# Attention scores of the last four pipeline turns alternate between two PSUM banks

## What was changed

Two helpers pick the PSUM bank of a fill. In turns without `scan` (16 and 17) the odd fills of `scores` go to a second bank, `ring0` in turn 16 and `qb` in turn 17; in turns without `prep` (15 to 18) the odd fills of `head_scores` go to `pb`. With two banks a fill waits for the readout of the fill before the last one. Matmuls, reductions, exponentials and the order of instructions on every engine stay as they are.

```diff
--- before.py
+++ after.py
@@ -532,6 +532,14 @@
 
             return t.rearrange("p (c d) -> p c d", d=D)
 
+        def maxima_bank(f, scan, query):
+
+            return s0 if scan or f % 2 == 0 else ring0 if query else qb
+
+        def weights_bank(f, prep):
+
+            return wb if prep or f % 2 == 0 else pb
+
         def token_block(t, k, shift=0):
 
             return t[:, bass.ds(k + shift, 1), :].rearrange("p a t -> p (a t)")
@@ -641,7 +649,7 @@
                             if f >= RD:
                                 act.wait_ge(S["pv"], at_w("pv", (f - RD) // QUAD + 1))
                             act.wait_ge(S["st"], at_w("st", f + 1))
-                            nc.scalar.activation(PT[:, f % RD], wb[:].rearrange(two, t=T), ACT.Exp,
+                            nc.scalar.activation(PT[:, f % RD], weights_bank(f, prep)[:].rearrange(two, t=T), ACT.Exp,
                                                  bias=zero[:], scale=float(DK) ** -0.5).then_inc(S["pt"], 1)
 
                     def decay(g, j):
@@ -867,7 +875,7 @@
                         for f in range(first, last):
                             c, e, h = f // 8, f % 2, f // 2 % 4 * 2
                             dve.wait_ge(S["smax"], at_m("smax", f + 1))
-                            nc.vector.tensor_reduce(mx[:, c, e * HS + h:e * HS + h + 2], s0[:].rearrange("p (g m) -> p g m", m=T),
+                            nc.vector.tensor_reduce(mx[:, c, e * HS + h:e * HS + h + 2], maxima_bank(f, scan, query)[:].rearrange("p (g m) -> p g m", m=T),
                                                     AX.X, ALU.max).then_inc(S["mx"], 1)
 
                     if prep:
@@ -1076,11 +1084,15 @@
                                 if weigh:
                                     pe.wait_ge(S["mxp"], at_w("mxp"))
                                 pe.wait_ge(s_stack, stacked)
-                            if f >= 1:
+                            if f == 1 and not scan and not query:
+                                pe.wait_ge(S["vc"], at_m("vc"))
+                            if scan and f >= 1:
                                 pe.wait_ge(S["mx"], at_m("mx", f))
+                            elif f >= 2:
+                                pe.wait_ge(S["mx"], at_m("mx", f - 1))
                             rows = slice(64 * e, 64 * e + KR)
                             for n in range(2):
-                                ins = mm(s0[:, n * T:(n + 1) * T], stack[p][rows, 0, h + n, c * P:(c + 1) * P],
+                                ins = mm(maxima_bank(f, scan, query)[:, n * T:(n + 1) * T], stack[p][rows, 0, h + n, c * P:(c + 1) * P],
                                          stack[p][rows, 1, h + n, :], start=True, stop=True)
                             ins.then_inc(S["smax"], 1)
 
@@ -1089,11 +1101,15 @@
                         e, n = h % 2, h // 2
                         if h == 0:
                             pe.wait_ge(s_mrow, placed)
-                        else:
+                        elif prep:
                             pe.wait_ge(S["pt"], at_w("pt", h))
+                        elif h >= 2:
+                            pe.wait_ge(S["pt"], at_w("pt", h - 1))
+                        elif scan:
+                            pe.wait_ge(S["softp_a"], now("softp_a"))
                         rows = slice(64 * e, 64 * e + KR + 3)
                         for c in range(NC):
-                            ins = mm(wb[:, c * T:(c + 1) * T], stack[1 - p][rows, 1, n, c * P:(c + 1) * P],
+                            ins = mm(weights_bank(h, prep)[:, c * T:(c + 1) * T], stack[1 - p][rows, 1, n, c * P:(c + 1) * P],
                                      stack[1 - p][rows, 0, n, :], start=True, stop=True)
                         ins.then_inc(S["st"], 1)
```

## What the kernel has to compute

```python
h = layernorm(x) * (1 + ca) + sa
x = x + ga * ssm(h)                                  # scan over 256 tokens
h = layernorm(x) * (1 + cb) + sb
x = x + gb * ffn(h)

def ffn(x):
    x = x + msa(layernorm(x))
    return x + moe_mlp(layernorm(x))                 # one expert per token

def msa(x):                                          # per head, DK = 8
    attn = softmax(q @ k.T / sqrt(DK))               # 256 x 256 per head
    return (attn @ v) @ w_proj
```

## Where the time went without the edit

| | |
|---|---|
| median of 3 runs | 1398.2 us (1397.66 to 1402.95) |
| profiled execution: time / span | 1400.76 us / 1399.0 us |
| busy in the span | PE 1072.4 us (77%), DVE 994.0 us (71%), ACT 808.1 us (58%), GpSimd (POOL) 497.7 us (36%) |
| mean granted TensorE clock | 0.820 of full speed |
| maxima reduction, L870 | 256 times, 684 ns each |
| exponential, L644 | 256 times, 683 ns each |

### One profiled run, no edit

One profiled execution on the slowest core, in us unless ns is written; L12 is line 12 of the kernel. 1 busy time (PEld: TensorE's weight loads), 2 busy tenths in 40 slices (PEclk: granted clock), 3 DMA queues, 4 the chain that ended last, 5 costly groups with the idle time before them and its releaser, 6 DMA issues. The chain is left out here.

```text
span 1399.0 us, 17384 instructions
## 1 busy us (share of the span) xinstructions
PE 1072.4 (77%) x5052; PEld 554.7 (40%) x5053; DVE 994.0 (71%) x1373; ACT 808.1 (58%) x1527; POOL 497.7 (36%) x300
## 2 busy tenths in 40 slices
PE   1037667798988988898989897898887775754993
PEld 0024334344443434444444444343443332313991
DVE  2029889798989888898989898988888734303332
ACT  0045565676867777777777686767775442231440
POOL 2015474352434343343435343434333301601550
PEclk8558889698999889898989899989997855555995
DMA  9930000101000000001010100000000101101224
GB/s 254 112 1 1 0 23 1 23 1 24 4 21 10 14 18 5 23 1 23 0 23 0 23 4 19 9 14 18 5 23 1 24 0 33 45 1 28 67 60 126
DMA packets 71269, 37.86 MB, mean 27 GB/s; under 512 B 18098, under 2 KB 67778, under 8 KB 71234
## 3 DMA queue, kind: packets, MB, share of 16 engines
q1 hardware_dynamic: 68930, 32.69, 12.5%
q0 software_dynamic: 2304, 4.76, 1.0%
HBM read 12.27 MB, written 12.17 MB: 17 GB/s over the span
## 5 line engine op out<-in xcount | busy, mean ns | idle before, releaser
L586 POOL TENSOR_TENSOR H<-H,c_s 128x1024 f32<-128x1024 f32 x128 | 316.8, 2491 | 400.6 <-DVE H L858 400.6
L1064 PE MATMUL bank<-H,ident 128*128 128x512 f32 x512 | 286.4, 694 | 12.7 <-POOL H L586 12.7
L858 DVE TENSOR_TENSOR_SCAN H<-dA,H 128x2048 f32<-128x2048 f32 x64 | 283.7, 4433 | 0.2
L655 ACT ACTIVATE dA<-dt_s,zero,a_neg 128x255 f32<-128x255 f32 x512 | 260.2, 588 | 11.8 <-DVE dt_s L987 11.2
L644 ACT ACTIVATE PT<-bank,zero 128x512 f32<-128x512 f32 x256 | 174.9, 683 | 124.4 <-PE bank L1096 122.5
L870 DVE TENSOR_REDUCE mx<-bank 128x2 f32<-128x512 f32 x256 | 175.0, 684 | 74.3 <-PE bank L1083 71.0
L851 DVE TENSOR_TENSOR H<-u_s,bank 128x512 f32<-128x512 f32 x256 | 160.9, 678 | 12.0 <-PE bank L1064 7.8
L1096 PE MATMUL bank<-stack 51*128 51x256 bf16 x512 | 111.3, 302 | 57.4 <-ACT PT L644 45.5
L1064 PEld LDWEIGHTS bank<-H,ident 128*128 128x128 f32 x512 | 107.0, 224 | 121.7 <-issue 101.1
L1083 PE MATMUL bank<-stack 48*128 48x256 bf16 x512 | 109.0, 297 | 36.2 <-DVE mx L870 35.9
L1049 PE MATMUL bank<-bc,pick 96*128 96x256 bf16 x512 | 101.5, 288 | 31.2 <-DVE H L851 24.7
(11 more groups left out here) (223 smaller groups left out, 1500.9 us busy)
## 6 DMA issues: line engine op xcount, KB each, us to landing
stack<-qk_p SPq DMA_DIRECT2D x384, 32.0 KB
sorted_x<-xf_all SPq DMA_DIRECT2D x10, 512.0 KB
x_all<-in_x SPq DMA_DIRECT2D x1, 2048.0 KB
w<-in_w SPq DMA_DIRECT2D x1, 2048.0 KB
out<-y_s SPq DMA_DIRECT2D x16, 128.0 KB, 1.7
stack<-mx_p SPq DMA_DIRECT2D x96, 4.0 KB
dA<-sorted_x SPq DMA_DIRECT2D x20, 65.0 KB
H<-sorted_x SPq DMA_DIRECT2D x20, 65.0 KB, 1.9
```

Of the source, the lines that this page charges most:

```text
L586: tt(h, h, c.to_broadcast([P, NH, 2, T]), ALU.mult).then_inc(S["hc"], 1)
L655: last = nc.scalar.activation(dA[g % 2][:, j * U + n, 1:T], dt_u[:, j, 1:T], ACT.Exp, bias=zero[:], scale=a_neg[:, j, unit * U + n:unit * ...
L858: nc.vector.tensor_tensor_scan(flat, dA[g % 2][:].rearrange("p z t -> p (z t)"), flat, 0.0, ALU.mult, ALU.add).then_inc(S["scan"], 1)
L1064: last = mm(yb[:], ident[:], Hv[g % 2][:, :, n], start=g == 0 and n == 0, stop=g == NU - 1 and n == U - 1)
```

## Measured

The kernel now needs 1.5% less time.

The changed kernel takes 1377.9 us (median of 6 runs, 1377.22 to 1379.72). The kernel before took 1399.01 us over 6 runs that belong to the same comparison. The ratio is 0.9854, with a 95% interval from 0.9832 to 0.9876: 17.3 to 23.5 us faster. The profiled execution has a span of 1376.2 us, against 1399.0 us before.

What follows compares the result with a forecast made beforehand. In drained turns the chain of TensorE's fill and the other engine's readout of one score bank sets the time. Savings of 8.5, 6.5, 5 and 0.5 us sum to 20.5: 1398.2 - 20.5 = 1377.7, predicted 1378 us, range 1368 to 1387.

Steps and rivals of the forecast that it cites:

- Last turn: Turn 18: block period falls from 6.74 to 4.7 us, 2 us in each of three blocks, some 2.5 us ahead: 8.5 us.
- Turn 17: Both kinds of fill interleaved: block falls from 7.53 to about 5.5 us; three blocks and serial last maxima give 6.5 us.
- Turn 16: With early turn 17: TensorE idles 6.0 us for exponentials, 6.5 us for maxima; query-stage chain covers part, so 5 us.
- Turn 15: Turn bound by the scan on VectorE, so the change gives only 0.5 us.
- The way to the other side: Expert phase: earlier pipeline end keeps its granted clock at 0.50 longer, time ends near 1410 us; chance of slower 0.03.
- the sum of 20.5 us: Turns 15 to 18: total saving forecast, taken from 1398.2 us to give 1377.7 us.

## Review

### Why the prediction was right

The forecast was 1378 us, and 1377.9 us was measured. The main cause is the one it named: in the drained turns TensorE and the engine that empties the score bank waited for each other by turns, and with two banks and a looser wait the next fill is made while the last one is read. It is shown by two kernels. With both banks in use but the old waits put back the time is 1397.86 us, that of the kernel before. With the looser waits too, the four drained turns are 18.6 us shorter in the trace, while the exponential keeps its 683 ns. The Trainium skill says the same in "Perfetto Trace Analysis", section "Matmuls": independent matmul groups should rotate through PSUM banks so that the evacuation of one overlaps the matmuls of the next. The trace agrees: in the last turn the period from one block of `values` to the next is 4.76 us instead of 6.74 us. The kernel with both banks and the old waits (1397.86 us) adds that the rotation alone, without the looser wait, gives nothing. The forecast left out one thing that the looser waits also allow: two fills are made side by side, in the 0.61 us that one took. This weighs most in turn 17, where TensorE's busy time falls by more than its idle time; no run takes it away by itself.

- **Last turn, forecast 8.5 us, measured 8.3 us.** Only the softmax weights run there, so the period could be added up from rows: 1.9 us for a block of `values`, 0.6 us for the first fill, three exponentials (2.1 us) and 0.1 us of handover make 4.7 us; the trace has 4.76 us. The gain is 2.6 us ahead of the first block and 5.7 us over three periods, against 2.5 and 6 us in the forecast. The kernel with the weights alone alternating keeps this gain whole (17.71 us from first fill to last block, against 26.04 us before), the one with the maxima alone has none of it (26.05 us).
- **Turn 17, forecast 6.5 us, measured 7.5 us.** The period from block to block was forecast at 5.5 us, bounded by TensorE's own order of fills, and the saving at 6 us in three periods and 0.5 us behind them. The first period is 5.55 us, the next is 5.18 us, and three periods save 5.4 us. Ahead of the first block 1.4 us are saved, which the forecast put at nothing, and 0.7 us behind the last, where the granted clock was also higher for a while (0.67 against 0.50 in the stretch of 10 us from 1200 us on). That TensorE bounds the period is half right: in the first one it still idles 1.0 us, in waits for a maximum and an exponential. And the fills take TensorE less time, which was not forecast: of the 7.5 us only 2.2 us are idle time of TensorE, and 5.4 us are busy time, 4.8 us of it in the fills (12.1 us instead of 16.8 us), many of which are made two at a time. So here the forecast of fill and readout overlapping tells a part only, and the nearness of 6.5 to 7.5 us is in part luck; what this turn would gain without fills side by side stays open. That placing the tokens on VectorE keeps its place at the start of this turn was right too: after the change a fill still waits 4.07 us for the first maximum there. With only the fills for the softmax weights in two banks, or only those for the maxima, this turn gains 3.0 or 3.1 us: the wait taken from one partly reappears on the other, so the whole is more than the two parts.
- **Turn 16, forecast 5 us, measured 2.6 us.** This is the term that was mis-sized. TensorE's idle time for both kinds was counted, less a share for the query chain; but the turn ends with the landing of the maxima rows, which SyncE sends only after 24 transfers of the queries and keys (15.7 us). From the first of these to the first fill of turn 17 it is 21.3 us before and after, so only what shortened the query chain ahead of it counted; the finished maxima waited 5.2 us for SyncE, where it was 4.1 us. The kernel with the maxima alone gains 0.2 us in this turn, the one with the weights alone 2.4 us. With the rows sent by ScalarE this stretch falls to 17.4 us in one trace; the median of that kernel, 1375.34 us, is not told apart from 1377.9 us. "DMA: Bandwidth & Descriptors" of the Trainium skill, section "Issuing engines are not separate DMA queues", says that starting transfers from several engines only saves the time on the issuing sequencer, usually small beside the transfer. Here that time is what the turn waits for, 15.7 us for 24 transfers.
- **Turn 15, forecast 0.5 us, measured 0.2 us.** It was forecast to be bound by the scan on VectorE, which is busy 52.5 of 66.0 us there; no run tests this.
- **Where luck came in.** The two traces also differ by 3.3 us ahead of turn 15, where every engine does the same. The four kernels of the experiments have that point at 1047.1 to 1049.3 us, the one that is no faster than before included; the profiled execution of before was late there, at 1051.3 us. It is scatter and belongs to no cause. So the sum of 20.5 us met the measured 21.1 us partly by luck: 18.6 us of it is traced to the drained turns, where turn 16 gave 2.4 us less than its term and turn 17 1.0 us more. Against 19 later runs of the kernel before (1397.96 us) the gain is 20.1 us.
- **The way to the other side**, a later rise of the clock in the expert phase that would bring the time to 1410 us, did not come: from the last placing of tokens to the end it is 127.1 us before and 126.1 us after. Its price of 1410 us was worked out from no row.

### What to carry to other kernels

Where two engines hand one bank back and forth and nothing else runs, the period is the sum of fill, readout and two handovers: 1.44 us here, with a fill of 0.61 us and an exponential of 0.69 us. With a second bank and a wait for the fill before the last, it came close to the longer side alone: two exponentials in 1.44 us. Such a period can be added up from rows (4.7 us forecast, 4.76 us measured, with the block of `values` in it). Look also at what else the looser wait sets free: here two fills ran side by side. Where several such chains share one engine's fixed order, free them together: one alone moves part of its wait to the other (3.0 and 3.1 us alone, 7.5 us together). And before a turn's idle time is counted as gain, find the last thing its end waits for; here it was a queue of transfers on an engine that hardly figures in the profile.

### What was not expected of the hardware

The same instructions in the same order ran at two granted clocks. In turn 16 of the changed kernel the rows of engine times per stretch (PE, PEld, DVE, ACT, POOL, then the granted clock) read:

```profile
1120.00:1130.00 10.00, 8.94 (x40) 3.87 (x40) 3.14 (x6) 3.81 (x7) 0.00 (x0) 0.50 0.00 0
1130.00:1140.00 10.00, 8.34 (x37) 3.55 (x38) 3.92 (x7) 4.04 (x8) 0.00 (x0) 0.50 0.00 0
```

and in the kernel whose maxima rows go through ScalarE, ahead of that edit:

```profile
1120.00:1130.00 10.00, 8.47 (x54) 3.89 (x57) 4.32 (x9) 4.52 (x9) 0.00 (x0) 0.78 0.00 0
1130.00:1140.00 10.00, 7.83 (x62) 3.18 (x54) 4.45 (x8) 5.80 (x11) 0.00 (x0) 0.83 0.01 2
```

The stretch from the first fill of turn 16 to its first query transfer took 33.6 us where the granted clock was mostly at the lower of its two levels (1.2 GHz; mean 0.56) and 28.2 us where it was mostly at the higher (2.4 GHz; mean 0.81). What the engines did before was the same work, and the study does not say why the clock rose in one and not in the other; a single trace can hold 5 us of this kind, a quarter of the effect studied here.

Two fills that lie on different partitions and go to different banks were made in the time of one: 0.61 us for four matmuls after, 0.61 us for two before. Issuing the six small transfers took ScalarE 5.12 us and SyncE 4.09 us.
